# First norm, codes and half of the blank rows beside the plan; 16-bit bucket one-hots; narrower building products

**Profiler page.** The page is one execution under the profiler, slowest core; times in us unless marked ns, Lnnn a source line. Parts: engine busy times, 40 slices in busy tenths (PEclk is TensorE's granted clock), DMA queues, the critical chain, the costliest instruction groups (busy, mean ns, idle before and its releaser), DMA issues.

```text
span 2674.9 us, 38099 instructions
## 1 busy us (share of the span) xinstructions
PE 2181.2 (82%) x12228; PEld 1753.9 (66%) x12228; DVE 1388.7 (52%) x4150; ACT 800.2 (30%) x1707; POOL 1341.2 (50%) x1386
## 2 busy tenths in 40 slices
PE   2388788888879987888888888899985788888878
PEld 2166666666668875666666666599973666666667
DVE  7765555655542334777767767643334333333333
ACT  0433233333335432444444444422234000000000
POOL 1466666666640015666656656300015666666663
PEclk8589888899889997999999999999995787888888
DMA  3622222222323434444444444242203333333332
GB/s 112 249 84 80 69 80 71 81 69 85 99 95 116 155 109 118 112 108 112 109 106 111 110 106 110 78 151 87 85 20 101 92 98 98 97 102 98 99 99 63
DMA packets 191706, 269.11 MB, mean 101 GB/s; under 512 B 115891, under 2 KB 138172, under 8 KB 191244
## 3 DMA queue, kind: packets, MB, share of 16 engines
q0 software_dynamic: 58656, 140.66, 18.4%
q1 hardware_dynamic: 132844, 125.92, 15.3%
HBM read 203.52 MB, written 62.93 MB: 100 GB/s over the span
## 4 chain that ended last, share of the span: by engine, by line
PE 60%; another core or an unknown queue 11%; issue 10%; DVE 10%; ACT 7%; DMA 1%; DVEq 1%; SPq 0%; ACTq 0%
PE bank L2619 8%; PE bank L2928 8%; PE bank L2620 8%; PE bank L2614 5%; PE bank L2756 4%; PE bank L2938 4%; PE bank L2655 3%; PE bank L2643 2%; PE bank L2773 2%; PE bank L2908 2%; PE bank L2867 2%; DVE arena L3230 2%; PE bank L2857 2%; PE bank L2699 2%
## 5 line engine op out<-in xcount | busy, mean ns | idle before, releaser
L2300 POOL DMA_INDIRECT arena<-table_qd,arena x442 | 444.9, 1007 | 493.5 <-DMA table_qd<-arena 217.2
L2313 POOL DMA_INDIRECT arena<-table_h,arena x416 | 402.6, 968 | 225.9 <-issue 106.9
L2291 POOL DMA_INDIRECT payload<-arena x416 | 412.1, 991 | 126.9 <-issue 126.9
L2928 PE MATMUL bank<-arena 128*128 128x128 f32 x1664 | 286.7, 332 | 96.2 <-issue 50.5
L2928 PEld LDWEIGHTS bank<-arena 128*128 128x128 f32 x1664 | 256.6, 238 | 156.5 <-issue 96.1
L2756 PE MATMUL bank<-arena 128*128 128x256 f32 x884 | 253.7, 407 | 98.4 <-issue 42.1
L2619 PE MATMUL bank<-first_upper,block_r 128*128 128x258 f32 x625 | 300.6, 483 | 40.0 <-ACT arena L2344 34.3
L2620 PE MATMUL bank<-later_lower,block_r 128*128 128x256 f32 x1250 | 304.1, 280 | 0.0
L3437 DVE TENSOR_TENSOR arena<-arena,bank 128x256 f32 x208 | 87.8, 422 | 383.4 <-remote 203.9
L3031 DVE TENSOR_SCALAR arena<-code,arena 128x128 bf16<-128x128 f16 x600 | 161.6, 269 | 230.5 <-PE bank L2614 133.0
L2614 PE MATMUL bank<-arena 128*128 128x400 bf16 x600 | 220.3, 371 | 57.7 <-ACT arena L2344 40.8
(11 more groups left out here) (263 smaller groups left out, 4406.6 us busy)
## 6 DMA issues: line engine op xcount, KB each, us to landing
arena<-table_a SPq DMA_DIRECT2D x50, 800.0 KB
table_a<-arena SPq DMA_DIRECT2D x25, 800.0 KB
payload<-arena SPq DMA_DIRECT2D x26, 561.0 KB, 7.4
arena<-payload SPq DMA_DIRECT2D x221, 66.0 KB
arena<-in_payload POOLq DMA_DIRECT2D x52, 264.0 KB
arena<-table_qd,arena POOLq DMA_INDIRECT x442
payload<-arena POOLq DMA_INDIRECT x416
arena<-table_h,arena POOLq DMA_INDIRECT x416
```

The lines of the kernel that those rows point to most:

```text
L2291: pool.indirect_dma_start(payload, bass.IndirectOffsetOnAxis(ap=place[:, t:t + 1], axis=0), pay[g % 2][:, k * PAYW:(k + 1) * PAYW], None). ...
L2300: pool.indirect_dma_start(entry(s, QAT, SW), None, table_qd, bass.IndirectOffsetOnAxis(ap=entry(s, 1, 2, I32), axis=0)).then_inc(s_g[s], 16)
L2313: pool.indirect_dma_start(gathered(t % NS4), None, table_h4, bass.IndirectOffsetOnAxis(ap=src4[:, t:t + 1], axis=0)).then_inc(s_g[t % NS4 ...
L2928: mm = pe.matmul(bank[g % 3][:, c * P:c * P + P], gathered(t % NS4)[:, c * P:c * P + P], words(4096 + 256 * (g % 4) + P * k, P), start=(k ...
```

**Starting point.**

| | us |
|---|---|
| median of 3 runs | 2676.11 (2663.02 to 2696.4) |
| the profiled execution's own time | 2676.73 |
| its span | 2674.9 |
| verdict of the plan written, at | 45.66 |
| first operation of VectorE on the direct path, at | 51.09 |
| first dense product, at | 120.55 |
| last tile's counts stored, at about | 728.1 |
| busy over the span: TensorE, VectorE, ScalarE, GpSimd | 2181.2, 1388.7, 800.2, 1341.2 |
| mean granted clock of TensorE | 0.891 of full speed |

**Computes.**

```python
h = jnp.maximum(_layernorm(x, axis=-1), 0.0)
x = x + _L0_gnn_ref(h, edge_index, W1l, b1, W1r, W2l, b2, W2r)     # mean over senders, twice (sage)
h = jnp.maximum(_layernorm(x, axis=-1), 0.0)
x = x + _L1_gnn_ref(h, edge_index, edge_attr_64, ...)              # message MLP per edge, sum at row = src, GRU
h = jnp.maximum(_layernorm(x, axis=-1), 0.0)
x = x + _L2_gnn_ref(h, src, dst, ...)                              # sum over neighbours, MLP, batch norm
h = jnp.maximum(_layernorm(x, axis=-1), 0.0)
x = x + _L3_gnn_ref(h, edge_attr_4, edge_attr_10, ..., src, dst)   # tensor-product messages, sum at dst

# layer 0, with n nodes:
deg = segment_sum(ones, dst, num_segments=n);  inv_deg = 1.0 / maximum(deg, 1.0)
def sage(h, Wl, b, Wr):
    agg = segment_sum(h[src], dst, num_segments=n) * inv_deg[:, None]
    return agg @ Wl.T + b + h @ Wr.T
z = sage(relu(sage(x, W1l, b1, W1r)), W2l, b2, W2r)
```

**Change tried.**

- **Plan.** The window starts are computed first; the one-hots come later, in two halves, with all operands in 16 bits (`hi_b`, `weight` and `bin_row_b` are bfloat16) and in another order (`hist` is runs of 4 edges x 25 buckets x 4). `shift_by`, `toward`, `home`, `code_base` and `code400` are made here, the last on GpSimd. TensorE's 104 column sums follow the 26 products.
- **First norm.** It moves ahead of the branch, split into `norm_stats`, `norm_scale`, `norm_upper`, placed between plan steps; ScalarE does subtract, relu and scale in one operation. Its buffers lie elsewhere in memory.
- **SP in the plan.** Codes stored (and one more block behind them, `outside`), 13 of 26 blank-row stores, window loads of tiles 0 and 1. The verdict waits for the norm (`d_h0`), the column sums, the blank stores and the window loads.
- **Window loads** take edges i x 128 + p for partition p (three pieces of 8 bytes a partition) in place of 3p + i (one piece of 24 bytes). So the i-th group of 128 can't hold the first 4i receivers of a window (which the plan now tests), and `build` and the wide one-hot skip the first 100 i columns: 400, 300, 200.
- **ScalarE** signals `d_moved` after the first copy; the second (`stage_window`) reads the first's result one window later and signals `d_staged`, for which SP's store waits.
- **Direct path.** The other 13 blank stores come ahead of the weights; tile 0's 24 one-hots and eight of tile 1's come first; `bins_before`, two spreads and two `places` stand in tile 1.

```diff
 def plan_sync(sp):
+            sp.wait_ge(s_plan, 8)
+            sp.dma_start(codes[0:EP, :].rearrange("(p k) c -> p k c", p=P), enc).then_inc(d_codes, 16)
+            sp.dma_start(codes[EP:EP + WCAP, :].rearrange("(p i) c -> p (i c)", p=P), outside).then_inc(d_codes, 16)
+            sp.wait_ge(d_blank, 1)
+            for q in range(TILES2 // 34):
+                blank_rows(sp, q)
+            sp.wait_ge(d_codes, 32)
+            sp.wait_ge(s_plan, 24)
+            load_windows(sp, 0)
+            load_windows(sp, 1)
...
+                             codes[ds(at, WCAP), :].rearrange("(i p) c -> p i c", p=P)).then_inc(d_win[j % 2], 16)
...
 def plan_scalar(act):
+                    nc.scalar.activation(norm_t[k], x[:, n * D:n * D + D], ACT.Relu, scale=dev_inv[:, k:k + 1],
+                                         bias=mean_neg[:, k:k + 1]).then_inc(d_hi, 1)
...
 def plan_vector(dve):
+            norm_stats(0)
+            V.tensor_copy(hi_b, hi_i).then_inc(s_plan, 1)
+            V.tensor_scalar(weight, half_i, float(RADIX - 1), 1.0, ALU.mult, ALU.add).then_inc(s_plan, 1)
...
+            for half in halves:
+                V.tensor_tensor(hist[:, half], row_4.unsqueeze(1).to_broadcast([P, NGC // 2, NT, 4]),
+                                hi_4[:, half].unsqueeze(2).to_broadcast([P, NGC // 2, NT, 4]), ALU.is_equal).then_inc(s_plan, 1)
+            norm_scale(0)
...
+            norm_stats(1)
+            for half in halves:
+                V.tensor_tensor(hist[:, half], hist[:, half], weight_4[:, half].unsqueeze(2).to_broadcast([P, NGC // 2, NT, 4]),
+                                ALU.mult).then_inc(s_plan, 1)
+            norm_upper(0)
+            norm_scale(1)
+            norm_stats(2)
...
+            norm_upper(4)
+            dve.wait_ge(d_h0, NT)
+            dve.wait_ge(d_tot, 1)
+            dve.wait_ge(d_iota, 5)
+            dve.wait_ge(d_blanked, 16 * (TILES2 // 34))
+            for b in range(2):
+                dve.wait_ge(d_win[b], 16 * 8)
...
 def direct_sync(sp):
+            for q in range(TILES2 // 34, TILES2 // 17):
+                blank_rows(sp, q)
...
-                sp.wait_ge(d_moved, 8 * j + 8)
+                sp.wait_ge(d_staged, 8 * j + 8)
                 sp.dma_start(table_a[j * P:j * P + P, :].rearrange("p (s d) -> p s d", d=P),
                              stage_of(j)).then_inc(d_ast[j % 2], 16)
                 if j + 2 < NT:
-                    load_windows(j + 2)
+                    sp.wait_ge(d_one, 24 * (j + 1))
+                    load_windows(sp, j + 2)
...
 def direct_scalar(act):
-                counts = bank[u % 2][:, 0:CODES].rearrange("p (d s) -> p s d", d=WIN)
-                nc.scalar.copy(block_of(j)[:, :, WIN * w:WIN * w + WIN], counts)
-                nc.scalar.copy(stage_of(j)[:, :, WIN * w:WIN * w + WIN], counts).then_inc(d_moved, 1)
+                nc.scalar.copy(block_of(j)[:, :, WIN * w:WIN * w + WIN],
+                               bank[u % 2][:, 0:CODES].rearrange("p (d s) -> p s d", d=WIN)).then_inc(d_moved, 1)
+            def stage_window(j, w):
+                if w == 0 and j >= 2:
                     act.wait_ge(d_ast[j % 2], 16 * (j // 2))
                 if w == 0 and j == 1:
                     act.wait_ge(d_blanked, 16 * (TILES2 // 17))
+                act.wait_ge(d_moved, 8 * j + w + 1)
+                nc.scalar.copy(stage_of(j)[:, :, columns], block_of(j)[:, :, columns].bitcast(F32)).then_inc(d_staged, 1)
...
 def direct_tensor(pe):
-                pe.matmul(bank[u % 2][:, 0:CODES], onehot_lo[k % 8], onehot_code[k % 8],
+                pe.matmul(bank[u % 2][:, first_code(i):CODES], onehot_lo[k % 8], onehot_code[k % 8][:, first_code(i):CODES],
...
+                    if j == 1 and s == 4:
+                        bins_before()
+                    if j == 1 and s in (12, 20):
+                        rank(s // 20)
...
 def direct_vector(dve):
+            one_hots(0, 0, 24)
+            one_hots(1, 0, 8)
...
+            bins_before()
             spread_prefix(0)
-            for j in range(NT + 4):
+            one_hots(1, 8, 16)
+            spread_prefix(1)
+            places(0)
+            one_hots(1, 16, 24)
+            spread_prefix(2)
+            places(1)
+            one_hots(2, 0, 8)
+            for j in range(2, NT + 4):
```

More of the change, by code:

```diff
@@ L58 @@
 CODES = WIN * NT
-FAR = 256
+EARLY = 4
+FAR = 128
 LIN = ET + FAR + 1
@@ L620, in signals @@
             return [signal(f"{name}{k}") for k in range(n)]
-        d_win = signals("d_win", 2)
+        d_win = [sem(f"d_win{k}") for k in range(2)]
         d_ast = signals("d_ast", 2)
@@ L1955, in general_vector, with load_windows, blank_rows @@
                 mm.then_inc(s_fin, 1)
+        def load_windows(sp, j):
+            for w in range(8):
+                at = sp.value_load(start_i[0:1, 8 * j + w:8 * j + w + 1], min_val=0, max_val=EP)
+                sp.dma_start(window[j % 2][:, 6 * w:6 * w + 6].rearrange("p (i c) -> p i c", c=2),
+                             codes[ds(at, WCAP), :].rearrange("(i p) c -> p i c", p=P)).then_inc(d_win[j % 2], 16)
+        def blank_rows(sp, q):
+            rows = payload.rearrange("(p r) w -> p (r w)", p=P)
+            sp.dma_start(rows[:, q * 17 * PAYW:(q + 1) * 17 * PAYW], blank).then_inc(d_blanked, 16)
         def plan_sync(sp):
@@ L1973, in plan_gpsimd, with plan_scalar @@
                            allow_small_or_imprecise_dtypes=True).then_inc(s_const, 1)
+            nc.gpsimd.iota(bin_row, [[1, NT], [0, 4]], base=0, channel_multiplier=0,
+                           allow_small_or_imprecise_dtypes=True).then_inc(d_iota, 1)
+            pool.wait_ge(d_iota, 1)
+            nc.gpsimd.tensor_copy(bin_row_b, bin_row).then_inc(d_iota, 1)
+            blank_i = words(at_edge + 800, 17 * PAYW, I32).rearrange("p (r w) -> p r w", w=PAYW)
+            nc.gpsimd.memset(blank.rearrange("p (r w) -> p r w", w=PAYW)[:, :, 1:PAYW], 0.0)
+            nc.gpsimd.memset(blank_i[:, :, 0:1], NP).then_inc(d_blank, 1)
+            nc.gpsimd.iota(turn_row, [[0, NT], [1, 4]], base=0, channel_multiplier=0,
+                           allow_small_or_imprecise_dtypes=True).then_inc(d_iota, 1)
+            nc.gpsimd.iota(picked, [[1, CODES]], base=0, channel_multiplier=0,
+                           allow_small_or_imprecise_dtypes=True).then_inc(d_iota, 1)
+            pool.wait_ge(d_iota, 4)
+            nc.gpsimd.tensor_copy(code400[:, :], picked).then_inc(d_iota, 1)
+            for n in range(NT):
+                pool.wait_ge(d_upper, n + 1)
+                upper = norm_u[n % NB].bitcast(F32)
+                nc.gpsimd.tensor_copy(upper0(n)[:, 0:D], upper)
+                nc.gpsimd.tensor_tensor(lower0(n), norm_t[n % NB], upper, ALU.subtract).then_inc(d_h0, 1)
+        def plan_scalar(act):
+            for i in range(NTURNS):
+                act.wait_ge(d_ln, NB * (i + 1))
+                nc.scalar.activation(dev[:, :], moments[:, :, 1], ACT.Sqrt, bias=eps[:, 0:1]).then_inc(d_dev, 1)
+                act.wait_ge(d_t, i + 1)
+                for k in range(NB):
+                    n = NB * i + k
+                    if i:
+                        act.wait_ge(d_h0, n - NB + 1)
+                    nc.scalar.activation(norm_t[k], x[:, n * D:n * D + D], ACT.Relu, scale=dev_inv[:, k:k + 1],
+                                         bias=mean_neg[:, k:k + 1]).then_inc(d_hi, 1)
         def plan_tensor(pe):
-            pe.wait_ge(s_plan, 11)
+            pe.wait_ge(s_plan, 18)
+            pe.matmul(bank[1][:, 0:NW], ones[:, :], steps, start=True, stop=True).then_inc(s_plan_pe, 1)
+            pe.wait_ge(s_plan, 30)
             for c in range(NCK):
@@ L1979, in plan_tensor @@
             mm.then_inc(s_plan_pe, 1)
-            pe.wait_ge(s_plan, 21)
-            pe.matmul(bank[1][:, 0:NW], ones[:, :], steps, start=True, stop=True).then_inc(s_plan_pe, 1)
-            pe.wait_ge(s_plan, 40)
+            for g in range(NGC):
+                mm = pe.matmul(bank[7][0:GC, g:g + 1], weighed(g // 4)[:, g % 4 * GC:g % 4 * GC + GC], ones_b[:, 0:1],
+                               start=True, stop=True)
+            mm.then_inc(d_tot, 1)
+            pe.wait_ge(s_plan, 44)
             pe.matmul(bank[2][:, 0:1], ones[:, :], small[:, 4:5], start=True, stop=True).then_inc(s_plan_pe, 1)
@@ new lines, in plan_vector @@
+            V.tensor_copy(starts[:, 0:NW], bank[1][:, 0:NW]).then_inc(s_plan, 1)
+            dve.wait_ge(s_plan, 23)
+            V.tensor_scalar(start_i[:, :], starts[:, 0:NW], float(EP), None, ALU.min).then_inc(s_plan, 1)
+            V.tensor_tensor(bad[0], starts[:, 1:NW + 1], starts[:, 0:NW], ALU.subtract).then_inc(s_plan, 1)
+            V.scalar_tensor_tensor(bad[1], iota_row[:, 1:NT + 1], -float(PER_TILE), starts[:, 8:NW + 1:8],
+                                   ALU.mult, ALU.add).then_inc(s_plan, 1)
@@ L2042, in plan_vector @@
-            V.tensor_copy(starts[:, 0:NW], bank[1][:, 0:NW]).then_inc(s_plan, 1)
-            dve.wait_ge(s_plan, 28)
```

(7 more changed lines are left out.)

298 lines of the change are left out of this document (137 added, 161 removed).

**After the run.** Run time went down by 1.0%.

| | before | after |
|---|---|---|
| median of 4 runs each, us | 2669.57 | 2642.73 |
| span of the profiled execution, us | 2674.9 | 2631.7 |
| plan's verdict | 45.7 | 67.0 |
| first dense product | 120.6 | 82.5 |
| store of tile 1's counts (SP) | 140.1 | 115.1 |

The ratio is 0.9897, with a 95% interval of 0.9856 to 0.9939: some 1% faster, 27 us by the medians: within the 2% that I had set as the bound, though the interval excludes "no change".

The account below looks back on a forecast made before the run. The prediction took the scatter to pace the building loop, TensorE stalling once a tile until a scatter group ends. Opening 28 us plus loop 8 us made 36 us off 2676.73, giving 2641 us, range 2602 to 2668.

Parts of the forecast that it names:

- The 16-bit one-hots: Plan's two one-hot operations over 10,400 columns, each 11.0 us before, forecast at 5.5 us each with all-16-bit operands.
- The lower bound: Plan's one-hots: least time for 10,400 columns, 2.8 us, from the slope of one-source 16-bit comparisons.
- Starts known: Plan: window starts known at 27.4 us, after window counts, first norm statistics, conversions and a 16-bit operation.
- Verdict: End of the plan: verdict waits for the first norm's fifth turn, about 70 us, not 45.7.
- Tile 2: Building of tile 2 can start at 110 to 112 us instead of 140.1: 28 us gained.
- SP's chain: After the branch, SP issues blank stores (15.9 us), seven loads (5), tile 0's counts, then tile 2's windows (11.7).
- The loop: Building loop, 23 tiles: paced by scatter groups, so a tile falls from 25.6 towards 24.9 us; 16 at most, 8 taken.
- The terms hidden there: Building loop: narrower products 23 us, second copy off the chain 28 at most, both hidden if stalls end with scatter groups.
- A: Main case: the scatter paces the building loop; 2641 us, own range 2625 to 2655, chance 0.55.
- B: Building loop: stall has a length of its own, the loop takes the whole gain; 77 us, 2600 us, chance 0.2.
- C: Opening gives less: 16-bit operations stay at 11.0 us or first tiles stall more; 17 us, 2660 us, chance 0.2.
- D: Building loop: window loads in three times the pieces become the period; 200 us slower, 2877 us, chance 0.05.

Follow-up runs that it names:

- one scatter in eight: One scatter per group of eight issued, waits scaled, seven of eight payload rows unwritten: changed kernel 2526.4 us, ratio 0.9269; kernel before 2565.7 us, ratio 0.9387.

**Why the prediction held, point by point.**

- **The 16-bit one-hots** were taken at 5.5 us each and took 5.64 and 5.61. The lower bound, a slope from one-source operations, was not in reach. The Trainium skill, VectorE: DVE Perf Modes, section "The perf-mode tier table", gives two elements a cycle for `tensor_tensor` where all is 16-bit; the trace agrees, with 11.0 against 5.6 us for 10,400 columns, and so does the run with one wide operand.
- **Starts known** at 27.4: they are written at 27.55. **Verdict** at 70: 67.0, since the fourth turn's cuts began at 55.9 and not at 58, and from there GpSimd's ten pairs of copy and subtraction follow without a break. The column sums took 4.97 us, not the 9.2 of the earlier trace rows: there the granted clock was 0.50, here it was 1.00, which the working did not ask; they ended at 48.0 in place of 52, and no row has VectorE waiting for them. **Direct path** at 75: 72.3, the 5.3 us of the branch being 5.1. **First dense product** at 85: 82.5.
- **Tile 2** at 110 to 112: 110.6. The gain is 29.9 us by tile 2's first building product, 28 forecast, and 25.0 by tile 1's store, which the change itself moves back by a window. SP's chain was the right one: 15.9 us of blank rows as said, 6.0 for the seven loads (I took 5), 13.5 for the windows (I took 11.7). That the end fits is partly luck: the chain began at 71.4 in place of 75 and took about as much longer. I had put the smaller pieces at 0.05 us a load; in the plan 16 loads took 19.6 us in place of 17.15, 0.15 us a load.
- **The loop** was given 8 us and gave 7.0 by the building products (12.9 by the stores). Its mechanism was right in the part that decided the forecast (paced by the scatters; one scatter in eight shows it), and wrong in its form. I read it as a stall that ends with a group; then a tile can't be shorter than two groups, 24.9 us. But a pause in the middle removes stalls rather than shortening them, and a group that grew from 12.6 to 15.0 us left the tile at 18.6. It is a loss that dense scatters cause, and a stall mostly ends when they pause. That the loop's term came out near is partly chance: the tile with stalls was 2.8 us longer in another call.
- **The terms hidden there**: narrow products 23 us by my working, 0.8 x 23 = 18 measured without the pacing; the second copy off the chain at most 28, measured 2, also without the pacing. The chain's 4.4% for L2344 was the copy's own time, 66 pieces of 0.43 us. The chain does not say what is won without it: with one scatter in eight the kernel before, with both copies ahead of the release, has TensorE busy for 390.0 us of 390 (150 to 540), so the copy holds nothing up there.
- **Sum**: 36 us by my count, 36.9 at the last building product, 37.7 at the last tile's store. From there to the end, some was given back (12.6 us before table_pd, above) and some came in stages that the change doesn't touch: from the first rows of table_pd to the end of the span it is 1864.7 us after and 1876.8 before, 12 us that I put down to the spread of the runs (25 us in four runs of after). The medians show 27. A slip in the working: A's lower bound, 2625, is not what its terms give with the loop at 24.9, which is 2676.7 - 28 - 16 = 2633.
- **Rivals**: B fell with the one-scatter runs, C with the 16-bit rows, D with windows that take 9.4 to 13.7 us of SP's time in a tile.

**What to carry to other kernels.**

When TensorE's waits in a loop have no name, look at what GpSimd issues at that moment, and thin it out before anything of the loop is made shorter: here a narrower product and an earlier release were worth 0.9 us a tile, and one wait on GpSimd, a line, some 6. An engine that mostly issues DMAs and is "off the path" can be the one that sets the pace. A line's share of the chain is a bound from above and not its worth; and a stage moved earlier is worth what the last queue ahead of the next stage (SP's here) lets through.

**What the runs showed of the hardware.**

- Scatters of 128 rows, issued by GpSimd 1.27 us apart, cost the loop 6.9 us of every 25, most visibly in ScalarE's start of a copy; at 1.39 us apart 4.4, at 1.52 0.5. TensorE is held up by itself too: 22 products with no wait in the program between them took 11.0 us (740.8 to 751.9), where 0.12 us each is the pace before. DMA engines were busy for 0.30 of the time only, and the last scatter of a group landed 1.5 us after its issue (2.0 in the median with one scatter in eight), so no backlog of data shows. Why ScalarE, VectorE and TensorE are held up is open. The instruction queues have 48 packets from 130 to 670 us, some two a tile, and some of them come 1 to 3 us ahead of a stall; but none comes within 10 us of the start of the stall shown above, and without stalls there are as many (45 from 130 to 510 us).
- The Trainium skill, Runtime: NRT & Kernel Launch, section "Instruction fetch mechanics", says that crossing from one block of instructions to the next is mostly hidden. With one scatter in eight the trace agrees, TensorE being busy for 380.0 of 380 us; with all of them no run here settles whether it is the fetches that are held up.
- A stall is paid for twice: 4.9 us of standing a tile (105.6 / 21.6), and then slower products, 20.1 us busy a tile (434.4 / 21.6) in place of 18.1, so 2.0: together the 6.9 that the runs show. The lower clock behind a stall (0.50 from 265 to 270 us) accounts for most of the second part: a mean of 0.93 over 540 us is an estimate of 1.7 us a tile.
